# A ternary feed-forward: row steps taken ahead, the shift on ScalarE, the tile loop written out

## What was changed

The largest magnitude of every row, the step and its inverse are computed for all 16 tiles at once by VectorE, ahead of its first use in the weights block. The products of step and weight scale are two instructions for all tiles. ScalarE does the multiply-and-shift of the rows, one tile ahead of their rounding, into two slots; it does so between the last gate group of a step and the copy of turned rows. VectorE keeps only the rounding. The loop is written out, so every wait and bank number is a constant.

```diff
--- before.py
+++ after.py
@@ ternary_weights @@
+def row_steps(dve, m, q):
+    dve.tensor_reduce(q.top_x[:], m.x_tok[:], AX.X, ALU.max, apply_absolute_value=True)
+    dve.drain()
+    dve.tensor_scalar(q.step_x[:], q.top_x[:], 1.0 / 127.0, QUANT_EPS, ALU.mult, ALU.add)
+    dve.drain()
+    dve.reciprocal(q.inv_x[:], q.step_x[:])
...
         @block.vector
         def _(dve):
             dve.tensor_copy(ident_b[:], m.ident[:]).then_inc(ident_made, 1)
+            row_steps(dve, m, row)
             for i in range(WEIGHTS):
                 dve.wait_ge(added, i + 1)
...
@@ ternary_ffn @@
+        q.top_x, q.step_x, q.inv_x = (sb(n, [P, B * NT]) for n in ("top_x", "step_x", "inv_x"))
...
-        shifted_x, quant_x, quant_xt = sb("shifted_x", [P, D]), ...
+        shifted_x, quant_x, quant_xt = sb("shifted_x", [P, 2, D]), ...
...
-        top_x, step_x, inv_x, step_gate, step_up = (sb(n, [P, 2]) for n in (...))
+        step_gate, step_up = (sb(n, [P, B * NT]) for n in ("step_gate", "step_up"))
...
         def pipeline(engine, step):
-            for t in range(2):
-                step(t, t)
-            with engine.Fori(1, (LAST - 1) // 2) as i:
-                for slot in range(2):
-                    step(i * 2 + slot, slot)
-            for t in range(LAST - 1, LAST + 3):
+            for t in range(LAST + 3):
                 step(t, t % 2)
...
         @block.scalar
         def _(act):
+            def shift_x(t, slot):
+                if t >= 2:
+                    act.wait_ge(s.x_ready, t - 1)
+                act.activation(shifted_x[:, slot, :], m.x_tok[:, t, :], ACT.Identity, bias=round_col[:],
+                               scale=q.inv_x[:, t:t + 1]).then_inc(s.x_shifted, 1)
...
                         act.activation(gated[:, slot, c * 512:(c + 1) * 512], ga[c % 2], ACT.Silu,
-                                       scale=step_gate[:, slot:slot + 1]).then_inc(s.ga.free, 1)
+                                       scale=step_gate[:, t:t + 1]).then_inc(s.ga.free, 1)
+                if t + 2 <= LAST:
+                    shift_x(t + 2, slot)
                 ...
                     turned_x(t + 1, other)
...
             act.wait_ge(s.made, 1)
+            shift_x(0, 0)
+            shift_x(1, 1)
+            act.wait_ge(s.steps_ready, 1)
             turned_x(0, 0)
...
             def quantise_x(t, slot):
-                x, at = m.x_tok[:, t, :], slice(slot, slot + 1)
-                dve.drain()
-                dve.tensor_reduce(top_x[:, at], x, AX.X, ALU.max, apply_absolute_value=True)
-                quantum(top_x, step_x, inv_x, slot)
-                dve.tensor_scalar(step_gate[:, at], step_x[:, at], w.scale[:, 0:1], None, ALU.mult)
-                dve.tensor_scalar(step_up[:, at], step_x[:, at], w.scale[:, 1:2], None, ALU.mult)
-                dve.drain()
-                dve.tensor_scalar(shifted_x[:], x, inv_x[:, at], ROUND_INT, ALU.mult, ALU.add)
-                dve.drain()
-                if not known(t) or t >= 2:
+                dve.wait_ge(s.x_shifted, t + 1)
+                if t >= 2:
                     dve.wait_ge(s.tq.full, x_bank(t - 2) + 1)
-                dve.tensor_scalar(quant_x[:, slot, :], shifted_x[:], ROUND_INT, 127.0, ...)
+                dve.tensor_scalar(quant_x[:, slot, :], shifted_x[:, slot, :], ROUND_INT, 127.0, ...)
...
             dve.tensor_copy(ident_b[:], m.ident[:]).then_inc(s.ident_made, 1)
+            dve.tensor_scalar(step_gate[:], q.step_x[:], w.scale[:, 0:1], None, ALU.mult)
+            dve.tensor_scalar(step_up[:], q.step_x[:], w.scale[:, 1:2], None, ALU.mult).then_inc(s.steps_ready, 1)
             quantise_x(0, 0)
             quantise_x(1, 1)
             pipeline(dve, step)
```

More of the change, by code:

```diff
@@ L2304, with ternary_weights @@
 ROUND_INT = 1.5 * 2.0 ** 23
-def ternary_weights(nc, m, w, w_gate, w_up, w_down):
+def row_steps(dve, m, q):
[4 more added lines that the diff above has]
+    dve.reciprocal(q.inv_x[:], q.step_x[:])
+def ternary_weights(nc, m, w, row, w_gate, w_up, w_down):
     WEIGHTS, PARTS = 3, 4
@@ L2439, in ternary_ffn @@
         sb, sem = allocator(nc, ctx, "tf")
-        w = Names()
+        w, q = Names(), Names()
+        q.top_x, q.step_x, q.inv_x = (sb(n, [P, B * NT]) for n in ("top_x", "step_x", "inv_x"))
         w.gate, w.up = sb("gate", [P, KD, INNER], BF16), sb("up", [P, KD, INNER], BF16)
         w.down, w.scale = sb("down", [P, KI, D], BF16), sb("scale", [P, 3])
-        ternary_weights(nc, m, w, w_gate, w_up, w_down)
-        shifted_x, quant_x, quant_xt = sb("shifted_x", [P, D]), sb("quant_x", [P, 2, D], BF16), sb("quant_xt", [P, 2, KD, P], BF16)
+        ternary_weights(nc, m, w, q, w_gate, w_up, w_down)
+        shifted_x, quant_x, quant_xt = sb("shifted_x", [P, 2, D]), sb("quant_x", [P, 2, D], BF16), sb("quant_xt", [P, 2, KD, P], BF16)
         gated, inner, shifted_h = sb("gated", [P, 2, INNER]), sb("inner", [P, 2, INNER]), sb("shifted_h", [P, INNER])
@@ L2447, in ternary_ffn @@
         ident_b, round_col = sb("ident_b", [P, P], BF16), sb("round_col", [P, 1])
-        top_x, step_x, inv_x, step_gate, step_up = (sb(n, [P, 2]) for n in ("top_x", "step_x", "inv_x", "step_gate", "step_up"))
+        step_gate, step_up = (sb(n, [P, B * NT]) for n in ("step_gate", "step_up"))
         top_h, step_h, inv_h, step_down = (sb(n, [P, 2]) for n in ("top_h", "step_h", "inv_h", "step_down"))
@@ L2453, in ternary_ffn @@
         s.tq, s.ga, s.up, s.mm = (Ring(sem, n) for n in ("tq", "ga", "up", "mm"))
+        s.steps_ready, s.x_shifted = sem("steps_ready"), sem("x_shifted")
         s.made, s.x_ready, s.h_top, s.h_shifted, s.h_ready = (sem(n) for n in ("made", "x_ready", "h_top", "h_shifted", "h_ready"))
@@ L2457, in ternary_ffn, with h_slot @@
         block = ctx.enter_context(nc.Block())
-        def known(t):
-            return isinstance(t, int)
         def x_bank(t):
-            return t * 3 - 4 if not known(t) or t > 1 else t
+            return t * 3 - 4 if t > 1 else t
         def h_bank(t, half):
-            return t * 3 + 3 + half - (max(0, t - (LAST - 2)) if known(t) else 0)
-        def h_slot(t, slot, half):
-            return h_bank(t - 1 if known(t) else slot + 1, half) % 2
+            return t * 3 + 3 + half - max(0, t - (LAST - 2))
+        def h_slot(t, half):
+            return h_bank(t - 1, half) % 2
         def pipeline(engine, step):
-            for t in range(2):
-                step(t, t)
-            with engine.Fori(1, (LAST - 1) // 2) as i:
-                for slot in range(2):
-                    step(i * 2 + slot, slot)
-            for t in range(LAST - 1, LAST + 3):
+            for t in range(LAST + 3):
                 step(t, t % 2)
@@ L2494, in turn_x @@
             def turn_x(t, slot):
-                n, bank = x_bank(t), tq[x_bank(slot + 2) % 2 if not known(t) else x_bank(t) % 2]
+                n, bank = x_bank(t), tq[x_bank(t) % 2]
                 pe.wait_ge(s.x_ready, t + 1)
@@ L2501, in step @@
                 other = 1 - slot
-                if not known(t) or t <= LAST:
+                if t <= LAST:
                     pe.wait_ge(s.tq.free, x_bank(t) + s.tq.size + 1)
@@ L2514, in step @@
                         last.then_inc(s.up.full, 1)
-                if not known(t) or t < LAST:
+                if t < LAST:
                     turn_x(t + 1, other)
-                if not known(t) or t >= 2:
+                if t >= 2:
                     pe.wait_ge(s.mm.free, t - 2 + 1)
@@ L2523, in step @@
                     last.then_inc(s.mm.full, 1)
-                if not known(t) or 1 <= t <= LAST + 1:
+                if 1 <= t <= LAST + 1:
                     pe.wait_ge(s.h_ready, t)
@@ L2529, in step @@
                         at = half * INNER // 2
-                        turn_tile(pe, tq[h_slot(t, slot, half)].bitcast(BF16), quant_h[:, other, at:at + INNER // 2],
+                        turn_tile(pe, tq[h_slot(t, half)].bitcast(BF16), quant_h[:, other, at:at + INNER // 2],
                                   ident_b[:], KI // 2).then_inc(s.tq.full, 1)
@@ L2540, in _ @@
         def _(act):
+            def shift_x(t, slot):
[3 more added lines that the diff above has]
+                               scale=q.inv_x[:, t:t + 1]).then_inc(s.x_shifted, 1)
             def turned_x(t, slot):
                 act.wait_ge(s.tq.full, x_bank(t) + 1)
-                bank = tq[x_bank(t if known(t) else slot + 2) % 2]
+                bank = tq[x_bank(t) % 2]
                 act.copy(quant_xt[:, slot, :, :], blocks_of(bank.bitcast(BF16), KD)).then_inc(s.tq.free, 1)
@@ L2562, in step @@
                         act.copy(quant_ht[:, other, half * KI // 2:(half + 1) * KI // 2, :],
-                                 blocks_of(tq[h_slot(t, slot, half)].bitcast(BF16), KI // 2)).then_inc(s.tq.free, 1)
+                                 blocks_of(tq[h_slot(t, half)].bitcast(BF16), KI // 2)).then_inc(s.tq.free, 1)
             act.wait_ge(s.made, 1)
+            shift_x(0, 0)
```

(24 more changed lines are left out.)

## What the kernel has to compute

```python
def _quant_weight(w):
    scale = jnp.mean(jnp.abs(w)) + EPS
    return jnp.clip(jnp.round(w / scale), -1.0, 1.0), scale

def _quant_act(x):
    s = jnp.max(jnp.abs(x), axis=-1, keepdims=True) / 127.0 + EPS
    return jnp.clip(jnp.round(x / s), -128.0, 127.0), s

def _qlinear(x, w):
    wq, ws = _quant_weight(w)
    xq, xs = _quant_act(x)
    return jnp.einsum('bsi,oi->bso', xq, wq) * xs * ws

gate = silu(_qlinear(x, w_gate))          # 512 -> 2048
up = _qlinear(x, w_up)                    # 512 -> 2048
x = _layernorm(x + _qlinear(gate * up, w_down))   # 2048 -> 512
```

## Where the time went without the edit

| what | value |
|---|---|
| time, median of three runs | 3102.58 us (3102.41 to 3107.42) |
| profiled execution, its own time | 3105.17 us |
| its span in the trace | 3103.4 us |
| weights block, first load issued | 2789.93 us |
| ScalarE's sums of the first and second weight piece begin | 2795.52 and 2798.19 us |
| pipeline block, first VectorE instruction | 2859.88 us |
| window 2950.20 to 2978.20 (two steps): PE, DVE, ACT busy | 23.49, 22.28, 14.06 us |
| VectorE starts rounding the rows of tile t+2 (L2592), same step as in rows 1 | 2959.76 us |
| granted TensorE clock in that window | 1.00 |
| window 3006.10 to 3035.80 (two steps): length, clock | 29.70 us, 0.94 |

### One profiled run, no edit

How to read it: one execution, slowest core, us unless ns; L and a number is a source line. 1 busy time by engine, 2 the same in 40 slices (tenths; PEclk the granted TensorE clock), 3 DMA queues, 4 the chain that set the end, 5 groups by cost and what they waited for, 6 DMA issues and landing times. The chain is left out here.

```text
span 3103.4 us, 40349 instructions
## 1 busy us (share of the span) xinstructions
PE 2781.8 (90%) x12377; PEld 1644.4 (53%) x12400; DVE 1839.6 (59%) x3505; ACT 1394.6 (45%) x2964; POOL 398.8 (13%) x437
## 2 busy tenths in 40 slices
PE   8999996889999976998998998996999999983887
PEld 4455453344688845655655655654555454433333
DVE  5666563524222155756756756753777777746776
ACT  4454442121133412543542642542667676745544
POOL 0310003003300041102102102102010101000010
PEclk9999998999899998999999999998999999995999
DMA  3390007002366634000000000001000000004000
GB/s 129 49 100 14 14 0 247 29 1 75 94 193 172 171 102 156 1 1 15 1 1 15 1 1 14 1 1 55 8 2 9 2 5 2 2 8 157 7 20 27
DMA packets 74599, 147.54 MB, mean 48 GB/s; under 512 B 11136, under 2 KB 27537, under 8 KB 71985
## 3 DMA queue, kind: packets, MB, share of 16 engines
q1 hardware_dynamic: 62976, 111.53, 11.2%
q0 software_dynamic: 11440, 33.77, 5.8%
HBM read 112.50 MB, written 31.22 MB: 46 GB/s over the span
## 5 line engine op out<-in xcount | busy, mean ns | idle before, releaser
L2207 DVE TENSOR_REDUCE x_neg_max<-bank 128x1 f32<-128x512 f32 x512 | 327.2, 684 | 96.1 <-PE bank L2052 95.5
L2159 ACT ACTIVATE x_weights<-bank 128x512 f32<-128x512 f32 x512 | 279.1, 600 | 127.1 <-PE bank L2063 122.3
L1507 PE MATMUL bank<-a_wo,a_att_cols 128*128 128x512 f32 x512 | 226.9, 594 | 7.8 <-DVE a_q_cols L1607 4.1
L1557 ACT ACTIVATE a_probs<-bank,a_neg_max 128x128 f32<-128x128 f32 (+3 forms) x256 | 138.4, 540 | 192.5 <-DVE a_neg_max L1655 192.2
L117 PE MATMUL bank<-all_ident,a_probs 128*128 128x128 f32 x1216 | 197.0, 275 | 16.3 <-DMA a_probs<-all_x_tok 16.3
L117 PEld LDWEIGHTS bank<-all_ident,a_probs 128*128 128x128 f32 x1216 | 155.3, 142 | 104.4 <-issue 52.5
L1549 ACT COPY a_probs_t<-bank 128x128 f32<-128x128 f32 (+3 forms) x256 | 108.7, 424 | 193.7 <-PE bank L117 193.7
L1220 DVE TENSOR_TENSOR moe_acc<-bank,moe_acc 128x512 f32 x79 | 54.6, 692 | 214.0 <-PE bank L935 214.0
L1482 PE MATMUL bank<-a_k_cols,a_q_cols 128*128 128x128 f32 (+3 forms) x512 | 176.8, 434 | 0.0
L1448 PE MATMUL bank<-a_x_high,a_w_high 128*128 128x512 f32 x320 | 137.3, 429 | 38.6 <-DVE a_q_cols L1607 12.9
L1686 POOL TENSOR_TENSOR a_w_low<-a_wqkv,a_w_high 128x512 fp32r<-128x512 f32 x64 | 81.4, 1272 | 591.0 <-ACT a_w_high L1520 591.0
(11 more groups left out here) (402 smaller groups left out, 5714.1 us busy)
## 6 DMA issues: line engine op xcount, KB each, us to landing
moe_item<-moe_items SPq DMA_DIRECT2D x79, 257.0 KB, 3.0
moe_item<-moe_items SPq DMA_DIRECT2D x79, 256.0 KB, 3.2
moe_items<-in_L_ffn_e_w POOLq DMA_DIRECT2D x40, 256.0 KB, 35.3
moe_sorted<-x_zeros POOLq DMA_DIRECT2D x1, 6144.0 KB, 22.8
moe_x_cols<-moe_sorted SPq DMA_DIRECT2D x24, 256.0 KB, 3.6
moe_mixed<-moe_acc SPq DMA_DIRECT2D x23, 256.0 KB, 3.3
all_x_tok<-in_x SPq DMA_DIRECT2D x1, 4096.0 KB, 17.7
x_x_rows<-all_x_tok SPq DMA_DIRECT2D x4, 1024.0 KB, 9.1
```

Source lines behind the costliest of these rows:

```text
L1507: last = pe.matmul(mm[g % 2], att_cols[:, h % HALF_HEADS, j * P:(j + 1) * P], wo[:, h, :], start=h == first, stop=h == end - 1)
L1557: act.activation(probs[:, n % SLOTS, 0:t], sc[n % 4][:, 0:t], ACT.Exp, bias=neg_max[:, n:n + 1], accum_out=row_sum[:, n:n + 1]).then_inc(s ...
L2159: act.activation(weights[:, chunk % 2, k, :], weight_banks[slot % 2], ACT.Exp).then_inc(s.weight.free, 1)
L2207: dve.tensor_reduce(neg_max[:, g % 2, j, h:h + 1], score_banks[slot % 3], AX.X, ALU.max, negate=True) \
```

## Expected

A step was taken as bound by a ring through three engines. Loop steps 8.7 us, steps 0 and 1 about 0.5 us and the start 1.0 us sum to 10 us less: 3093 us, range 3086 to 3099 us.

## Timing with the edit

Change in run time: -0.47%.

The changed kernel takes 3090.44 us (median of 5 runs, 3088.25 to 3091.63), the kernel before 3102.85 us beside it. The ratio is 0.9953 with a 95% interval of 0.994 to 0.9966, so 10.5 to 18.6 us are gone. The profiled execution took 3090.44 us, with a span of 3088.7 us.

A forecast was written before the change was run, and what follows sets the result against it.

The forecast's parts named there:

- the ring: Pipeline step: three engines bound it; TensorE waits 1.32 us for VectorE's first gate and up product, which comes after `quantise_x`.
- a step would save 0.6 us, and 0.25 us more in every second one: Loop steps: 0.39 us until VectorE waits for ScalarE, plus 0.19 us; with the 0.25 us, 8.7 us over twelve steps.
- the one step of the kernel before that had no such work: Step 14, without `quantise_x`: VectorE waits 2.25 us for ScalarE, then releases TensorE in 2.40 us against 2.59 us.
- the normalisation would no longer wait for GpSimd: End of a step: release of TensorE shortens from 2.59 to 2.40 us, and about 0.25 us more every second step.
- the clock could only cost: TensorE in the steps: denser, it gets the lower clock more often, 1.7 us each; with late code 3105 us; slower 0.04.
- the start would save 1.0 us: Pipeline start: loses 2.0 us of reduction, steps and shift, gains ScalarE's shift of about 0.65 us and two small products.
- the reduction of all rows would be free: Weights block: 16 x 0.69 = 11 us of reduction, in time in which VectorE waits for weights, costs nothing.
- writing the loop out should give little: Loop over tiles: writing it out should give little; no size was put on it.
- written-out code arrives late: Written-out loop: part of the strongest way to the other side, with the lower clock, for 3105 us; slower 0.04.
- ScalarE's extra work would cost nothing: ScalarE in a step: the extra 0.65 us sits where it waited for TensorE.

## Afterwards

### Why the time fell, and what the prediction had right and wrong

**The main cause.** In every step of the pipeline VectorE used to find the largest magnitude of the next rows (a reduction), their quantisation steps and their shift, about 2.1 us, on a ring on which TensorE waited for it. Without them the ring closes over ScalarE's shift of the hidden rows, for which VectorE now waits 2.06 us in each step, and a step takes 13.28 us in place of 13.83 and 14.13 us in turn. With that work moved and the loop kept the kernel's ratio to the one before was 0.9965; with the loop written out and nothing moved it was 0.9997. The pipeline stage fell from 243.5 to 226.8 us: 8.9 us by shorter steps, 6.8 us by four stretches at TensorE's lower clock that are gone, 1.1 us at the start.

**That a step would save 0.6 us, and 0.25 us more in every second one: right.** The trace after has 0.55 and 0.85 us, 8.9 us over steps 1 to 15 where 9.2 us were forecast. The limit was read correctly from the one step of the kernel before that had no such work. In the changed kernel VectorE waits 2.06 us per step for ScalarE's shift of the hidden rows. An extra reduction of 0.68 us put into this wait cost nothing (step 13.28 us); put behind it, it cost 0.59 us.

**That the normalisation would no longer wait for GpSimd: right, and larger in meaning than the prediction said.** In the trace before, the power of one column took 1.30 us in one step and 1.58 us in the next, each time beside VectorE's rounding of the hidden rows; now it is done before the rounding and takes 0.54 to 0.55 us. With the loop written out alone VectorE reached the rounding only 0.06 us after ScalarE was done, but the power still fell beside it, took 1.57 us, and the step stayed at 13.83 us. The two terms are tied: in the kernel before, VectorE's lateness hid the power's length, and when the lateness alone went (0.33 us of it), a wait of 0.43 us for the power stood in its place. The saving needs VectorE so far ahead that the power ends before the rounding begins. The Trainium skill, SBUF — State Buffer, section "Who interferes with whom", says that VectorE in a two-port mode, which a scalar-operand instruction can enter, and GpSimd exclude one another for a whole instruction, while a reduction does not contend on this chip. The traces agree in part: beside a reduction the power took 0.54 us, beside the rounding 1.30 to 1.59 us. That each shuts the other out they do not show, as only the power grew: with the loop written out alone one power began 0.26 us ahead of the rounding and still took 1.52 us, while the rounding took its usual 1.23 us.

**That the clock could only cost: wrong, and this is the term that the sum lacked.** The prediction named the lower TensorE clock as the way to a longer time, with a denser TensorE. It went the other way. The sum took the stretches that stood in the trace before as given, and put nothing down for their going. The kernel before has four steps with a stretch at the lower clock (1.2 GHz), about 1.69 us each, at the same steps in two traces; the changed kernel has none after its start. That is 6.8 us of the stage, beside 8.9 us of shorter steps. When an extra reduction was put ahead of the product for which TensorE waits, so that its wait grew from 0.76 to 1.35 us, three such stretches came back. They go with how long TensorE waits in the steps, and not with the form of the loop: none with the loop kept (its wait 0.86 us), three with the loop written out alone (1.3 us and more). In the kernel before and in the one written out alone, every stretch later than step 1 came right behind one of the longer waits (1.60 to 1.67 us), though not each of these waits brought one. But a longer wait also makes a longer step, and no run parts the two. The Trainium skill, TensorE: Matmul & The Clock Gate, section "HAM oscillation — how this bites in real kernels", tells of a matmul kernel whose pauses let the clock fall again and again; the traces here agree in direction, with 1.69 us lost each time.

**That the start would save 1.0 us: right in sum, 1.1 us, by parts that were off.** The first gate product came 1.83 us earlier after the block's begin. But the lower clock lasted longer into the products of step 0 (granted clock 0.50 in the first 4 us, against 0.50 in the first 2 us and 0.87 in the next 2 us before), and 0.7 us of that was lost again by the third column group of step 1, the first for which TensorE waits in this way. ScalarE's shift took 0.76 to 0.81 us, where 0.65 us had been estimated.

**That the reduction of all rows would be free: right.** It took 8.68 us, under the 11 us that sixteen single ones would take, and VectorE still waited 7.16 us for the first weight total.

**That writing the loop out should give little: right.** With this alone the kernel took 3102.86 us, ratio 0.9997, and the stage went from 243.5 to 240.7 us. Beside the moved work it is worth 0.10 us per step at most, 13.37 against 13.28 us, as the kernel with the loop kept also had three small instructions more. Whether written-out code arrives late is left open: with the loop written out alone VectorE twice stood still for 0.42 and 0.44 us with no wait that the profile shows, and these two steps took 14.17 us; the changed kernel has two such gaps as well, but its steps stayed at 13.28 us.

**That ScalarE's extra work would cost nothing: right, but it brings nothing either.** With the shift back on VectorE, the kernel took 3086.84 us and the stage 226.9 us. The largest magnitudes and the quantisation steps, taken ahead, relieve VectorE enough by themselves.

**The total: in the range, and in part by luck.** 10 us were forecast and the medians lie 12.4 us apart, in an interval of 10.5 to 18.6 us; the stage alone fell by 16.7 us, which by itself would give 3102.85 - 16.7 = 3086 us, the lower end of the forecast's range. Two kernels with the same stage as the changed one lay further below the kernel before beside them: 17.3 us with the shift back on VectorE, 18.2 us with the extra reduction in the wait. So the terms that the sum had came out near what was forecast, and the clock's 6.8 us were missing; part of them was probably hidden in the medians by differences ahead of the pipeline, as the changed kernel's trace reached it 2.0 us later than the one before. These differences arise in code which none of the kernels changes: in the eight traces the pipeline began between 2853.70 and 2866.97 us, while the weights block before it, with the reduction or without, took 69.9 to 70.2 us in each. Why the rest varies so was not tried. Nor was it shown what picks the steps in which the clock falls.

### What to carry to other kernels

Where engines wait for one another in a ring, look for a step of the same kernel that lacks the work to be moved: it shows the new limit, and a wait that stands there says how much of the saving will stay. Work that is moved off such a ring need not be moved further than into the next wait, as long as it fits there: 0.68 us of work in a wait of 2.06 us cost nothing. Price the clock as well: look in the trace before for stretches at the lower clock in the steps to be shortened. They may go with TensorE's waits, and here that was 6.8 of the stage's 16.7 us.

### What the runs showed of the hardware

- GpSimd's power of a 128x1 column takes 0.54 to 0.56 us when no rounding of the hidden rows runs beside it, 0.54 us also beside a VectorE reduction, and 1.30 to 1.59 us when it overlaps VectorE's rounding of 128x2048 float32 to bfloat16, which itself keeps its 1.22 to 1.26 us. From the timeline of the kernel before, one step and the next:

```profile
2961.97 0.15 DVE L2615 TENSOR_SCALAR tf_ln_var_eps<-tf_ln_mean_var 128x1 f32<-128x1 f32 x1
2962.04 0.20 DVE L2617 TENSOR_SCALAR tf_step_down<-tf_step_h,tf_scale 128x1 f32<-128x1 f32 x1
2962.20 1.30 POOL L2637 TENSOR_TENSOR tf_ln_rstd<-tf_ln_var_eps,all_minus_half 128x1 f32<-128x1 f32 x1 [12.56 <-DVE tf_ln_var_eps L2615]
2962.21 1.26 DVE L2621 TENSOR_SCALAR tf_quant_h<-tf_shifted_h 128x2048 bf16<-128x2048 f32 x1
```

```profile
2976.00 1.22 DVE L2621 TENSOR_SCALAR tf_quant_h<-tf_shifted_h 128x2048 bf16<-128x2048 f32 x1
2976.04 1.58 POOL L2637 TENSOR_TENSOR tf_ln_rstd<-tf_ln_var_eps,all_minus_half 128x1 f32<-128x1 f32 x1 [12.54 <-DVE tf_ln_var_eps L2615]
```

A start 0.26 us ahead of the rounding did not help, in the kernel with the loop written out alone:

```profile
2996.51 1.52 POOL L2632 TENSOR_TENSOR tf_ln_rstd<-tf_ln_var_eps,all_minus_half 128x1 f32<-128x1 f32 x1 [12.25 <-DVE tf_ln_var_eps L2610]
...
2996.77 1.23 DVE L2616 TENSOR_SCALAR tf_quant_h<-tf_shifted_h 128x2048 bf16<-128x2048 f32 x1 [0.22 <-issue]
```

- The stretches at the lower clock repeat: in two traces of the kernel before, whose pipelines began 1.8 us apart, they stand in the same four steps, and the steps' lengths agree within 0.02 us.
- One reduction of 128x8192 into 16 columns took 8.68 us; by estimate from single ones of 128x512, sixteen would take 16 x 0.69 = 11.0 us.
- The hardware loop on five engines, together with three small instructions that it needed, cost 0.10 us per step: 13.37 against 13.28 us.
